# Loads of x and stores of y issued in one fixed order on SyncE's queue

## The chip, the cores and the metric

The kernel runs on one core of a Trainium2 chip. The metric is the device time of one execution in microseconds (us). Engines are named as in the profile: PE is TensorE, PEld its weight loads, DVE is VectorE, ACT is ScalarE, POOL is GpSimd, SP is SyncE. A name with q (SPq, ACTq, POOLq) is the sequencer of that engine, which among other things issues DMAs.

## What is computed

An autoencoder of sparse rows: `h = sigmoid(x @ w + b)` and `y = sigmoid(h @ w.T)`, all float32. x and y are 1024 x 10202, w is 10202 x 32, b has 32 values. x and y are 41.8 MB each, w is 1.3 MB, so nearly all of the 85 MB of traffic is x coming in and y going out.

## The kernel before, in words

The 1024 rows are cut into 8 tiles (t = 0 to 7) of 128 rows, one row on each partition. The 10202 columns are cut into five chunks of 2048 (c = 0 to 4; the last one is shifted back so that it ends at the last column). For each chunk PE first turns the 16 blocks of 128 x 128 of x (`turn`, line 401, transposes through the identity), DVE copies the turned blocks out of PSUM (`copy_round`, line 330), PE multiplies them with w and sums (`add`, line 408), and after the last chunk of a tile a small product adds the quarters (line 416) and ACT makes h (`hidden`, line 288). The second product (`decode`, line 426) takes h against the columns of w, and ACT writes sigmoid of it into `y_sb` (`probs`, line 275, two activations of 128 x 1024 for each chunk).

PE's program interleaves two tiles. In step (t, c) it turns chunk c of tile t, adds chunk c-1 of tile t, and decodes chunk c-1 of tile t-1; in step (t, 0) it adds chunk 4 of tile t-1 and decodes chunk 4 of tile t-2. After step (7, 4) come the rest of tile 6 and the five chunks of tile 7.

`x_sb` and `y_sb` hold two tiles each, so tile t uses the half t % 2 and tile t+2 takes it over. A tile is moved in two DMAs (`MOVES = [0, 3]`): move 0 is chunks 0 to 2 (24,576 bytes of each row, 3.1 MB), move 1 is chunks 3 and 4 (16,232 bytes of each row, 2.1 MB).

Loads. SP issues tile 0 in five DMAs (line 171), w in three among them (lines 180 to 183) and tile 1 in three (line 189). Then its loop (lines 173 to 177, DMA at line 167) waits until PE has turned the chunks of a move of tile t (`round_turned`) and issues the same move of tile t+2. The last two of these are for tile 7, below called load (7, 0) and load (7, 1).

Stores. ACT issues them itself, from within `probs`: after the first of the two activations of a chunk it calls `store` for the chunk before (lines 279 to 284). `store` (lines 243 to 258) issues a DMA if that chunk ended a move, so a store of move 0 goes out behind the first activation of chunk 3, and a store of move 1 behind the first activation of chunk 0 of the next tile. Tile 0 has one store more, its chunk 0 (line 248). Before it writes into a half of `y_sb` again, `probs` waits that the store of two tiles before has landed (line 262).

In tiles 3 and 5 POOL stores a strip of 2010 columns of move 1 (lines 234 to 239, DMA at line 217) in its own queue, with small loads (line 213) before and between; ACT then stores only the last 2048 columns. SP waits for all stores at the end (lines 190 to 197).

ACT also loads the bias, in its first DMA (line 301).

Of the kernel before, what the change touches and what calls it, by code (L numbers as in the profile page):

```python
# [5 lines left out]
def rec_autoencoder(nc: bass.Bass, x: bass.AP, w: bass.AP, b: bass.AP, y: bass.AP):  # L6
# [19 lines left out]
    TILES = ROWS // P  # L26
    BLOCKS = -(-V // P)
    ROUND = 4
    ROUNDS = BLOCKS // ROUND
# [37 lines left out]
    def chunk_cols(c):  # L67

        start = min(c * CHUNK, V - CHUNK)
        return slice(start, start + CHUNK)  # L70
# [5 lines left out]
    def move_stop(k):  # L76

        return CHUNKS if k + 1 == len(MOVES) else MOVES[k + 1]

    ctx = ExitStack()  # L80
    with ctx:
# [81 lines left out]
        @block.sync  # L163
        def _(sp):
            def load(t, parity, k):
                cols = move_cols(k)
                sp.dma_start(x_sb[:, parity, cols], x_tiles[t, :, cols]).then_inc(x_loaded[parity * len(MOVES) + k], 16)

            def load_first(c):
                cols = slice(c * CHUNK, min(V, (c + 1) * CHUNK))  # L170
                sp.dma_start(x_sb[:, 0, cols], x_tiles[0, :, cols]).then_inc(x_there(0, c, x_first), 16)  # L171

            def tile_step(t, parity):
                for k in range(len(MOVES)):
                    sp.wait_ge(round_turned, ROUNDS * t + move_stop(k) * CHUNK_ROUNDS)
                    load(t + 2, parity, k)

            load_first(0)
            load_first(1)
            sp.dma_start(w_part[:, 0:W_FIRST, :], w_rows[:, 0:W_FIRST, :]).then_inc(w_loaded, 16)  # L180
            load_first(2)
            sp.dma_start(w_part[:, W_FIRST:, :], w_rows[:, W_FIRST:, :]).then_inc(w_more_loaded, 16)  # L182
            sp.dma_start(w_sb[:, CHUNKS - 1, :, :].rearrange("p m d -> p (m d)"), w_end_rows  # L183
                         ).then_inc(w_end_loaded, 16)
            load_first(3)
            load_first(4)
            for chunks in SECOND:
                cols = slice(chunks.start * CHUNK, min(V, chunks.stop * CHUNK))
                sp.dma_start(x_sb[:, 1, cols], x_tiles[1, :, cols]).then_inc(x_there(1, chunks.start, x_second), 16)
            with sp.Fori(0, (TILES - 2) // 2) as i:  # L190
                for e in range(2):
                    tile_step(2 * i + e, e)
            sp.wait_ge(first_stored, 16)
            for each in stored:
                sp.wait_ge(each, 16 * TILES // 2)
            for n in range(len(WIDE_TILES)):
                sp.wait_ge(wide_stored[n], 16)
                sp.wait_ge(rest_stored[n], 16)
                sp.wait_ge(moved_ahead[n], 16)
                sp.wait_ge(moved_between[n], 16)  # L200
# [39 lines left out]

        @block.scalar
        def _(act):
            def store(t, parity, c):

                if t == 0 and c == 0:
                    cols = chunk_cols(0)
                    act.wait_ge(probs_ready, probs_done(0, 0))
                    act.dma_start(y_tiles[0, :, cols], y_sb[:, 0, cols]).then_inc(first_stored, 16)
                for k in range(len(MOVES)):
                    if c + 1 == move_stop(k):  # L250
                        cols = move_cols(k)
                        if t == 0 and cols.start == 0:
                            cols = slice(CHUNK, cols.stop)
                        if t in WIDE_TILES and cols.start == WIDE_COLS.start:
                            cols = slice(WIDE_COLS.stop, cols.stop)
                        act.wait_ge(probs_ready, probs_done(t, c))
                        act.dma_start(y_tiles[t, :, cols], y_sb[:, parity, cols]
                                      ).then_inc(stored[parity * len(MOVES) + k], 16)

            def probs(t, parity, c, uses, logits=logit_ps):  # L260
                if uses is not None and c in MOVES:
                    act.wait_ge(stored[parity * len(MOVES) + MOVES.index(c)], 16 * uses)
# [9 lines left out]
                for n, e in enumerate((1, 0) if c == CHUNKS - 1 else (0, 1)):  # L272
                    if n and c == CHUNKS - 1:
                        act.wait_ge(probs_ready, probs_done(t, c - 1))
                    nc.scalar.activation(cols[:, e * per:(e + 1) * per, :],  # L275
                                         logits[:, e * per * BANK:(e + 1) * per * BANK].rearrange(
                                             "p (g v) -> p g v", v=BANK),
                                         ACT.Sigmoid).then_inc(probs_ready, 1)
                    if n == 0 and (uses is not None or c or parity):

                        if c:
                            store(t, parity, c - 1)
                        else:
                            store(t - 1, 1 - parity, CHUNKS - 1)

            def hidden(t, parity):
                act.wait_ge(sum_ready, t + 1)
# [29 lines left out]
            probs(TILES - 2, 1 - last, CHUNKS - 1, TILES // 2 - 1)  # L317
            for c in range(CHUNKS):
                probs(TILES - 1, last, c, TILES // 2 - 1, logit_ps if c % 2 else work_ps)
            store(TILES - 1, last, CHUNKS - 1)  # L320

        @block.vector
        def _(dve):
# [178 lines left out]
```

## Time and profile before

Three runs took 206.75, 207.56 and 206.15 us, the median is 206.75. The profiled execution took 208.52 us in all; the span in its trace, from the first to the last instruction, is 206.7 us, and 1.8 us lie around it.

| | before |
|---|---|
| median of three runs | 206.75 us |
| profiled execution, whole | 208.52 us |
| its span | 206.7 us |
| PE, PEld, DVE busy | 178.0, 129.1, 107.0 us |
| ACT, POOL busy | 80.8, 7.2 us |
| bytes moved | 85.00 MB, mean 411 GB/s over the span |
| mean granted clock of PE | 0.96 |

The page gives the busy time of each engine and, for each DMA queue, the packets, the bytes, and the time that the packets took as a share of 16 DMA engines over the whole span. Queue q1 is SP's, q10 is ACT's, q0 is POOL's (software_dynamic), and q8 and q14 fetch instructions. A row of the windows view gives a stretch, its length, the busy time of PE, PEld, DVE, ACT and POOL with instruction counts, the granted clock of PE, the mean busy share of the 16 DMA engines and the rate. The share is a ratio of packet durations to time, so it can pass 1 a little where packets overlap. A row of the source view for a DMA gives how long its issue took in ns and when the first and last were issued; the row on landing gives the time from issue until the last of the 16 engines has done its part. A row of the timeline gives start, length, engine, line, operation, count, and in brackets how long the engine sat idle before it and for whom.

### The profile page before, as it was taken

The numbers are of one execution on the slowest core, as the hardware profiler recorded it, in microseconds if no ns is written. First come the engines' busy times: TensorE is split into PE (matmuls) and PEld (weight loads), VectorE is DVE, ScalarE is ACT, GpSimd is POOL, SyncE is SP. The second block draws the span as 40 slices with busy tenths as digits, with TensorE's granted clock in tenths as the row PEclk, the third lists the DMA queues.
The fourth block names the chain that finished last, engine by engine and source line by source line (L and its number), as shares of the span: only waits on it lengthen the run. The fifth ranks groups of instructions, "written<-read, shape, count | busy, mean of one in ns | idle before, by whom it ended". The sixth has DMA issues, their size and how long they took to land.

```text
span 206.7 us, 5501 instructions
## 1 busy us (share of the span) xinstructions
PE 178.0 (86%) x2272; PEld 129.1 (62%) x2272; DVE 107.0 (52%) x177; ACT 80.8 (39%) x91; POOL 7.2 (3%) x20
## 2 busy tenths in 40 slices
PE   7884999999999999999999999999988999764000
PEld 6774877767777677776677767777656777311000
DVE  0696896655566545665466654666545566100000
ACT  3000003333653345534455434544342554399200
POOL 5000000000000000000000400000003000000000
PEclk9998799999999999999999999999999999999755
DMA  6999999999999999999999999999999999899991
GB/s 220 419 409 429 431 431 445 397 430 436 425 426 440 428 428 438 425 431 428 438 427 428 431 431 418 419 419 442 403 430 430 414 418 404 368 434 425 456 416 82
DMA packets 6544, 85.00 MB, mean 411 GB/s; under 512 B 904, under 2 KB 904, under 8 KB 1928
## 3 DMA queue, kind: packets, MB, share of 16 engines
q1 hardware_dynamic: 3568, 43.10, 49.6%
q10 hardware_dynamic: 2456, 39.73, 45.2%
q0 software_dynamic: 512, 2.06, 2.6%
q8 instruction: 5, 0.08, 0.2%
q14 instruction: 3, 0.02, 0.0%
HBM read 43.10 MB, written 41.79 MB: 411 GB/s over the span
## 4 chain that ended last, share of the span: by engine, by line
PE 59%; DMA 23%; ACT 5%; issue 2%; SPq 2%; DVE 1%; DVEq 0%; ACTq 0%
PE work_ps L401 30%; DMA x_sb<-in_r_x_dram 23%; PE work_ps L408 14%; PE logit_ps L426 14%; ACT y_sb L275 5%; PE work_ps L416 1%; DVE turned L330 1%; SPq L171 1%; SPq L182 0%; DVE w_cols L340 0%; SPq L183 0%; SPq L180 0%; ACT h_sb L288 0%; DVE quarters L336 0%; DVE bias L364 0%
## 5 line engine op out<-in xcount | busy, mean ns | idle before, releaser
L330 DVE COPY turned<-work_ps 128x512 f32<-128x512 f32 x160 | 99.4, 682 | 67.9 <-PE work_ps L401 67.7
L401 PEld LDWEIGHTS work_ps<-ident,x_sb 128*128 128x128 f32 x640 | 78.4, 195 | 31.8 <-issue 26.4
L275 ACT ACTIVATE y_sb<-logit_ps 128x1024 f32<-128x1024 f32 x74 | 71.8, 1025 | 63.6 <-PE logit_ps L426 63.6
L401 PE MATMUL work_ps<-ident,x_sb 128*128 128x128 f32 x640 | 89.5, 289 | 5.6 <-DMA x_sb<-in_r_x_dram 5.5
L426 PE MATMUL logit_ps<-w_cols,h_sb 32*128 32x512 f32 x296 | 42.2, 640 | 2.4 <-ACT y_sb L275 2.4
L408 PE MATMUL work_ps<-turned,w_sb 128*32 128x128 f32 x1280 | 44.1, 279 | 0.0
L408 PEld LDWEIGHTS work_ps<-turned,w_sb 128*32 128x32 f32 x1280 | 33.1, 111 | 5.8 <-issue 1.1
L288 ACT ACTIVATE h_sb<-work_ps,bias 128x128 f32<-128x128 f32 x8 | 2.9, 368 | 45.2 <-PE work_ps L416 45.2
L426 PEld LDWEIGHTS logit_ps<-w_cols,h_sb 32*128 32x128 f32 x296 | 11.6, 182 | 11.1 <-issue 6.7
L217 POOL DMA_DIRECT2D out_dram<-y_sb x4 | 2.7, 672 | 149.9 <-ACT y_sb L275 149.9
L416 PEld LDWEIGHTS work_ps<-quarters,same_d 128*128 128x128 f32 x16 | 2.4, 188 | 6.0 <-DVE quarters L336 5.2
L275 ACT ACTIVATE y_sb<-work_ps 128x1024 f32<-128x1024 f32 x6 | 6.0, 1089 | 0.0
L340 DVE STREAM_TRANSPOSE w_cols<-w_sb 128x512 f32<-128x512 f32 x5 | 5.1, 1026 | 0.0
L426 PE MATMUL work_ps<-w_cols,h_sb 32*128 32x512 f32 x24 | 3.4, 638 | 1.9 <-ACT y_sb L275 1.4
L462 PE MATMUL work_ps<-ident 128*128 128x128 f32 x16 | 3.7, 424 | 1.5 <-POOL ident L221 1.5
L416 PE MATMUL work_ps<-quarters,same_d 128*128 128x128 f32 x16 | 3.9, 326 | 0.4 <-DVE quarters L336 0.4
L462 PEld LDWEIGHTS work_ps<-ident 128*128 128x128 f32 x16 | 3.3, 228 | 1.5 <-POOL ident L221 1.5
L336 DVE COPY quarters<-work_ps 128x128 f32<-128x128 f32 x8 | 2.3, 292 | 2.8 <-PE work_ps L408 2.1
L426 PEld LDWEIGHTS work_ps<-w_cols,h_sb 32*128 32x128 f32 x24 | 1.0, 182 | 3.7 <-ACT y_sb L275 3.0
L213 POOL DMA_DIRECT2D spare<-in_r_x_dram x4 | 2.4, 592 | 0.3 <-issue 0.3
L304 ACT ACT_TABLE_LOAD x1 | 1.3, 1283 | 2.7 <-issue 2.7
L227 POOL TENSOR_SCALAR_AFFINE_SELECT same_d<-same_d 128x128 f32<-128x128 f32 x4 | 1.2, 310 | 0.6
(14 smaller groups left out, 2.4 us busy)
## 6 DMA issues: line engine op xcount, KB each, us to landing
out_dram<-y_sb ACTq DMA_DIRECT2D x7, 3072.0 KB, 22.9
x_sb<-in_r_x_dram SPq DMA_DIRECT2D x6, 3072.0 KB, 25.0
x_sb<-in_r_x_dram SPq DMA_DIRECT2D x7, 2029.0 KB, 26.2
out_dram<-y_sb ACTq DMA_DIRECT2D x6, 2029.0 KB, 20.7
x_sb<-in_r_x_dram SPq DMA_DIRECT2D x5, 1024.0 KB, 10.0
out_dram<-y_sb ACTq DMA_DIRECT2D x3, 1024.0 KB, 17.0
x_sb<-in_r_x_dram SPq DMA_DIRECT2D x1, 2048.0 KB, 22.3
out_dram<-y_sb ACTq DMA_DIRECT2D x1, 2048.0 KB, 15.8
```

Source lines behind the costliest of these rows:

```text
L213: return nc.gpsimd.dma_start(spare[0:rows, col:col + 8].rearrange("p (a b) -> p a b", b=4)[:, :, 0:2], x_tiles[0, 0:rows, 0:8].rearrange(" ...
L217: return nc.gpsimd.dma_start(y_tiles[t, rows, WIDE_COLS], y_sb[rows, t % 2, WIDE_COLS], max_dma_last_dim=4 * HALF)
L275: nc.scalar.activation(cols[:, e * per:(e + 1) * per, :], logits[:, e * per * BANK:(e + 1) * per * BANK].rearrange("p (g v) -> p g v", v=B ...
L288: nc.scalar.activation(h_sb[:, parity, :], sum_ps[:, P:2 * P], ACT.Sigmoid, bias=bias[:, 0:1]).then_inc(h_ready, 1)
L330: nc.vector.tensor_copy(turned[:, slot, :], bank[:, :]).then_inc(round_copied, 1)
L336: nc.vector.tensor_copy(quarters[:, :], sum_ps[:, 0:P]).then_inc(quarters_copied, 1)
L340: nc.vector.transpose(w_cols[:, c, :].rearrange("k (i m) -> k m i", i=D), w_sb[:, c, :, :]).then_inc(w_cols_ready, 1)
L401: ins = nc.tensor.transpose(bank[:, j * P:(j + 1) * P], blocks[:, m, :], ident[:, :])
L408: ins = nc.tensor.matmul(sum_ps[j * D:(j + 1) * D, 0:P], w_sb[:, c, r % CHUNK_ROUNDS * ROUND + j, :], turned[:, (parity * ROUNDS + r) % TU ...
L416: nc.tensor.matmul(sum_ps[:, P:2 * P], same_d[:, :], quarters[:, :], start=True, stop=True).then_inc(sum_ready, 1)
L426: ins = nc.tensor.matmul(logits[:, g * BANK:(g + 1) * BANK], h_sb[at, parity, :], w_cols[at, c, :], start=True, stop=True)
L462: nc.tensor.transpose(turn_ps[0][:, 0:P], ident[:, :], ident[:, :])
```

## The change

The stores leave ACT's program. SP issues them, in one straight list without a loop: the two loads of tile 2, the store of chunk 0 of tile 0, and then for each t from 1 to 8 the load of move 0 of tile t+2 (while there is one), the store of move 0 of tile t-1, the load of move 1 of tile t+2, the store of move 1 of tile t-1. Each load still waits for `round_turned`. Each store waits for `probs_ready` of the last chunk of its move, both activations. The DMAs have the same shapes, and POOL's strip stays. ACT issues the bias alone.

```diff
--- before.py
+++ after.py
@@ -170,10 +170,20 @@
                 cols = slice(c * CHUNK, min(V, (c + 1) * CHUNK))
                 sp.dma_start(x_sb[:, 0, cols], x_tiles[0, :, cols]).then_inc(x_there(0, c, x_first), 16)
 
-            def tile_step(t, parity):
-                for k in range(len(MOVES)):
-                    sp.wait_ge(round_turned, ROUNDS * t + move_stop(k) * CHUNK_ROUNDS)
-                    load(t + 2, parity, k)
+            def store(t, k):
+
+                cols = move_cols(k)
+                if t == 0 and k == 0:
+                    cols = slice(CHUNK, cols.stop)
+                if t in WIDE_TILES and cols.start == WIDE_COLS.start:
+                    cols = slice(WIDE_COLS.stop, cols.stop)
+                sp.wait_ge(probs_ready, probs_done(t, move_stop(k) - 1))
+                sp.dma_start(y_tiles[t, :, cols], y_sb[:, t % 2, cols]).then_inc(stored[t % 2 * len(MOVES) + k], 16)
+
+            def reload(t, k):
+
+                sp.wait_ge(round_turned, ROUNDS * t + move_stop(k) * CHUNK_ROUNDS)
+                load(t + 2, t % 2, k)
 
             load_first(0)
             load_first(1)
@@ -187,9 +197,18 @@
             for chunks in SECOND:
                 cols = slice(chunks.start * CHUNK, min(V, chunks.stop * CHUNK))
                 sp.dma_start(x_sb[:, 1, cols], x_tiles[1, :, cols]).then_inc(x_there(1, chunks.start, x_second), 16)
-            with sp.Fori(0, (TILES - 2) // 2) as i:
-                for e in range(2):
-                    tile_step(2 * i + e, e)
+
+            for k in range(len(MOVES)):
+                reload(0, k)
+            sp.wait_ge(probs_ready, probs_done(0, 0))
+            sp.dma_start(y_tiles[0, :, chunk_cols(0)], y_sb[:, 0, chunk_cols(0)]).then_inc(first_stored, 16)
+            for t in range(1, TILES + 1):
+                if t < TILES - 2:
+                    reload(t, 0)
+                store(t - 1, 0)
+                if t < TILES - 2:
+                    reload(t, 1)
+                store(t - 1, 1)
             sp.wait_ge(first_stored, 16)
             for each in stored:
                 sp.wait_ge(each, 16 * TILES // 2)
@@ -240,23 +259,6 @@
 
         @block.scalar
         def _(act):
-            def store(t, parity, c):
-
-                if t == 0 and c == 0:
-                    cols = chunk_cols(0)
-                    act.wait_ge(probs_ready, probs_done(0, 0))
-                    act.dma_start(y_tiles[0, :, cols], y_sb[:, 0, cols]).then_inc(first_stored, 16)
-                for k in range(len(MOVES)):
-                    if c + 1 == move_stop(k):
-                        cols = move_cols(k)
-                        if t == 0 and cols.start == 0:
-                            cols = slice(CHUNK, cols.stop)
-                        if t in WIDE_TILES and cols.start == WIDE_COLS.start:
-                            cols = slice(WIDE_COLS.stop, cols.stop)
-                        act.wait_ge(probs_ready, probs_done(t, c))
-                        act.dma_start(y_tiles[t, :, cols], y_sb[:, parity, cols]
-                                      ).then_inc(stored[parity * len(MOVES) + k], 16)
-
             def probs(t, parity, c, uses, logits=logit_ps):
                 if uses is not None and c in MOVES:
                     act.wait_ge(stored[parity * len(MOVES) + MOVES.index(c)], 16 * uses)
@@ -276,12 +278,6 @@
                                          logits[:, e * per * BANK:(e + 1) * per * BANK].rearrange(
                                              "p (g v) -> p g v", v=BANK),
                                          ACT.Sigmoid).then_inc(probs_ready, 1)
-                    if n == 0 and (uses is not None or c or parity):
-
-                        if c:
-                            store(t, parity, c - 1)
-                        else:
-                            store(t - 1, 1 - parity, CHUNKS - 1)
 
             def hidden(t, parity):
                 act.wait_ge(sum_ready, t + 1)
@@ -317,7 +313,6 @@
             probs(TILES - 2, 1 - last, CHUNKS - 1, TILES // 2 - 1)
             for c in range(CHUNKS):
                 probs(TILES - 1, last, c, TILES // 2 - 1, logit_ps if c % 2 else work_ps)
-            store(TILES - 1, last, CHUNKS - 1)
 
         @block.vector
         def _(dve):
```


## Rows read from the trace of the kernel before

**Rows 1.** the page, its first part and its DMA queues

```profile
PE 178.0 (86%) x2272; PEld 129.1 (62%) x2272; DVE 107.0 (52%) x177; ACT 80.8 (39%) x91; POOL 7.2 (3%) x20
...
q1 hardware_dynamic: 3568, 43.10, 49.6%
q10 hardware_dynamic: 2456, 39.73, 45.2%
q0 software_dynamic: 512, 2.06, 2.6%
```

**Rows 2.** windows of the core, last columns DMA share, GB/s

```profile
5.00:35.00 30.00, 25.21 (x322) 20.81 (x322) 23.11 (x38) 1.12 (x2) 0.00 (x0) 0.94 1.03 428
45.00:105.00 60.00, 60.00 (x790) 43.45 (x778) 35.29 (x60) 27.92 (x31) 0.00 (x0) 1.00 1.01 431
105.00:170.00 65.00, 63.82 (x843) 46.15 (x842) 37.31 (x62) 29.08 (x33) 4.36 (x7) 1.00 1.00 422
174.00:176.00 2.00, 2.00 (x41) 1.70 (x40) 2.00 (x4) 1.02 (x2) 0.00 (x0) 1.00 0.90 377
176.00:178.00 2.00, 2.00 (x48) 1.13 (x40) 0.17 (x1) 0.64 (x1) 0.00 (x0) 1.00 0.74 299
180.00:200.00 20.00, 6.62 (x50) 1.89 (x42) 0.00 (x0) 11.36 (x13) 0.00 (x0) 0.84 1.01 430
202.00:203.00 1.00, 0.00 (x0) 0.00 (x0) 0.00 (x0) 0.00 (x0) 0.00 (x0) 0.50 0.50 211
203.00:204.00 1.00, 0.00 (x0) 0.00 (x0) 0.00 (x0) 0.00 (x0) 0.00 (x0) 0.50 0.12 49
204.00:205.00 1.00, 0.00 (x0) 0.00 (x0) 0.00 (x0) 0.00 (x0) 0.00 (x0) 0.50 0.08 32
```

**Rows 3.** stores by source line 257, last six, and one issue's timeline row

```profile
L257 ACTq DMA_DIRECT2D out_dram<-y_sb x1: 338/338/338, 154.6 to 154.6; - x1
DMA to landing us min/median/max: 24.6/24.6/24.6
...
L257 ACTq DMA_DIRECT2D out_dram<-y_sb x1: 338/338/338, 164.7 to 164.7; - x1
DMA to landing us min/median/max: 17.0/17.0/17.0
...
L257 ACTq DMA_DIRECT2D out_dram<-y_sb x1: 338/338/338, 177.4 to 177.4; - x1
DMA to landing us min/median/max: 11.6/11.6/11.6
...
L257 ACTq DMA_DIRECT2D out_dram<-y_sb x3: 338/338/339, 183.2 to 192.3; - x3
DMA to landing us min/median/max: 10.7/12.6/13.8
...
188.67 0.34 ACTq L257 DMA_DIRECT2D out_dram<-y_sb  x1
```

**Rows 4.** loads by source line 167 (last two), then line 171

```profile
L167 SPq DMA_DIRECT2D x_sb<-in_r_x_dram x2: 333/333/333, 122.6 to 131.0; - x2
DMA to landing us min/median/max: 32.8/34.7/36.5
...
DMA to landing us min/median/max: 5.1/10.0/15.9
```

**Rows 5.** timeline of PE: turns of tile 7 that need its two loads

```profile
155.65 2.29 PE L401 MATMUL work_ps<-ident,x_sb 128*128 128x128 f32 x16 [1.18 <-DMA x_sb<-in_r_x_dram]
...
168.72 1.51 PE L401 MATMUL work_ps<-ident,x_sb 128*128 128x128 f32 x11
```

**Rows 6.** timeline of ACT, probabilities of tile 6, chunks 2 and 3

```profile
173.08 1.94 ACT L275 ACTIVATE y_sb<-logit_ps 128x1024 f32<-128x1024 f32 x2 [2.29 <-PE logit_ps L426]
177.36 1.02 ACT L275 ACTIVATE y_sb<-logit_ps 128x1024 f32<-128x1024 f32 x1 [2.34 <-PE logit_ps L426]
```

**Rows 7.** waits of SyncE's queue, whole span

```profile
SPq L167 <- PE work_ps L401: 115.8, 12, 12.5
```

## Prediction

> **What bounds the kernel now.** I read the page first. PE is busy for 178.0 of 206.7 us, DVE and the rest for far less, and the packets of queues q1, q10 and q0 took 49.6, 45.2 and 2.6% of 16 engines' span, together 97.4% [rows 1]. So the DMA engines are fuller than PE, and the next view has to say when they are not full. The windows say that: from 5 to 35 us (loads on q1 alone) they are full at 428 GB/s, from 45 to 105 us (loads and stores on two queues) at 431, from 105 to 170 us at 422, from 180 to 200 us (stores on q10 alone) at 430. Shares below one stand only in the stretch from 174 to 178 us (0.90 and 0.74), where 0.10 x 2 + 0.26 x 2 = 0.7 us of mean DMA time is lost, and in the drain: 0.50, 0.12 and 0.08 from 202 to 205 us [rows 2]. One of 16 engines is 0.0625, so in the last two microseconds one or two engines work on and the others have ended. The end belongs to the slowest engine, and a mean share does not show whether that one ever paused.
>
> The landings do, as a DMA has landed when its slowest engine has. Issue plus time to landing gives for the last six stores 154.6 + 24.6 = 179.2, 164.7 + 17.0 = 181.7, 177.4 + 11.6 = 189.0, 183.2 + 10.7 = 193.9, 188.7 + 12.6 = 201.3 and 192.3 + 13.8 = 206.1 us [rows 3] (the last three issues are one group there, with 188.67 in its own row; paired in order of issue, as one queue lands its DMAs). From 181.7 on the steps are 7.3, 4.9, 7.4 and 4.8 us. A move 0 gives each engine 8 rows of 24,576 bytes, so 7.3 us is 27 GB/s, times 16 431 GB/s, the full rate of the windows. The steps therefore contain no pause. The store of move 0 of tile 6 was issued at 177.4, 4.3 us before the slowest engine had finished the one before it. **The pause of 0.7 us in the mean belongs to the faster engines, and the slowest engine was busy through it.** That is why I don't count it as gain.
>
> **The change, part by part.** (1) Issue time. 17 stores cost ACT's queue 0.34 us each (338 ns, rows 3), 5.8 us in all. On ACT they cost nothing now: chunk 2 of tile 6 without an issue takes 1.94 us for two activations, and at chunk 3, with an issue beside the first, that one takes the same 1.02 us [rows 6]. On SP the 5.8 us are hidden by its waits for PE, 115.8 us in 12 waits [rows 7]. If SP had no such idle time, each issue would set back the next load by 0.34 us. The Trainium skill speaks against the change here: in "DMA: Bandwidth & Descriptors", section "Issuing engines are not separate DMA queues", issuing from several engines saves sequencer time and nothing else, so by that rule giving it up can only cost. By rule the sum is 0 to +5.8 us, by the row on SP's idle time it is 0, and I take 0.
>
> (2) Earlier stores. A store waited for the first activation of the next chunk, now for both of its own. For (6, 0), the activations end at 173.08 + 1.94 = 175.0 us, the old issue stood behind 177.36 [rows 6]: 2.3 us earlier. For the slowest engine this adds to a queue that is 6.7 us long then (181.7 - 175.0), so it gains nothing. The faster engines fill their 0.7 us and end by as much sooner, but the last landing at 206.1 is not theirs. Bounds: 0 (the slowest engine does the same bytes) and -0.7 us (it speeds up as the others shift their load). I take -0.3, nearer the first because of the unbroken steps, and not 0 because an engine that shares memory with the others may end a little sooner once they have ended.
>
> (3) Order of work on each DMA engine. Two queues shared it, now it is one list. The total on an engine stays, so the landings can be counted back from 181.7, which is the end of everything up to the store of tile 5. Behind load (7, 1) the list has store (4, 1) with 4.85 us, (5, 0) with 7.35, (5, 1) with a third of a move 0's bytes, 2.45, and POOL's strip with up to the same again. Load (7, 1) lands at 181.7 - 14.65 = 167.0, or 164.6 with the strip, and load (7, 0) 4.85 + 7.35 = 12.2 us before it, at 154.8 or 152.4. Now they land at 122.6 + 32.8 = 155.4 and 131.0 + 36.5 = 167.5 [rows 4]. PE turned them at 155.65, after a wait of 1.18 us, and at 168.72 [rows 5]. So the wait shrinks by 0.6 to 1.2 us and (7, 1) is in time even so. This shifts PE and ACT by as much, which lands on the same full queue: 0 for the end. Late next would be the half of `y_sb` that tile 6 overwrites: store (4, 0) lands just ahead of load (7, 1), at 159.8 to 162.2, with ACT there two chunk steps of 177.36 - 173.08 = 4.3 us before 173.08 [rows 6], at 164.5, or 1 us sooner without PE's wait: a margin of 1.3 to 4.7 us.
>
> (4) New waits on SP. Behind the wait for a store stands a load. Store (t-1, 0) needs the decode of step (t, 3) and two activations; the load behind it needs the turns of step (t, 4), which end later or with them. Store (t-1, 1) is ready in step (t+1, 0), two steps before the next load can be. No load is held up by more than the second activation's tail: 0.
>
> (5) Direction. One queue now changes between load and store about 21 times (ten loads alternate with ten stores). Before shows no such change in one queue. From below, consecutive DMAs of one direction join without a gap (the steps above): 0. From above, a lone DMA: the first load of tile 0, 1.05 MB, lands after 5.1 us [rows 4], of which 1.05 / 0.428 = 2.4 are data, so 2.7 us each and 57 us in all if each change drained the engine. A gain is not excluded either: 422 GB/s in the late stretch of two mixed queues against 431 in the earlier one [rows 2] is 1.4 us over 65 us. I take 0, by the joins inside one queue and because mixing two directions on one engine already runs at 431.
>
> Sum: 0 (issue) - 0.3 (earlier stores) + 0 (order) + 0 (waits) + 0 (direction) = -0.3 us. Against the profiled execution, 208.5 becomes 208.2 and its span 206.7 becomes 206.4. The median of the runs is 1.8 us below the profiled time and equals the span, so for the median: 206.75 - 0.3 = **206.4 us**.
>
> **The rivals.** *Faster: the slowest engine is slow because of the two queues.* Then one list evens the engines out and the end moves towards the mean. Engine time left between 202 and 205 us is 0.50 + 0.12 + 0.08 = 0.7 us [rows 2], so an even end lies at 202.7, and with the 0.7 us of the pause filled at 202.0; the last landing, at 206.1, stands up to 1.1 us behind the last window with work in it (205), so the case gives 202.8 to 203.8 us when the engines come out even, and up to 205 when they do so in part. For it: the rate falls late in the mixed stretch. Against: the uneven drain goes on unchanged through four stores on one queue. The same skill page, section "Latency and other measured facts", guesses that two of the engines are slower because of POOL's descriptor rings, which this change leaves. The trace shows late engines, not which or why; by that rule no time comes back.
>
> *Slower: each change of direction inside one queue leaves a gap.* Its place is every engine, about 21 times. It decides at once, as the engines have no spare time: 0.1 us each is +2.1 us and passes 1%; 0.1 to 0.2 us gives 208.5 to 210.6, I say 209. For it: nothing of the kind has been measured in one queue. Against: the joins of equal direction and the even mix on two queues.
>
> *The loads of tile 7 come late.* If loads of the last tiles lose the half share that a queue of their own gave them, PE waits at 155.65. To reach the end this must use up the 6.7 us by which store (6, 0) precedes the slowest engine: a delay of 9 us would give 208.7. Part 3 puts the landing earlier, not later.
>
> *The change does not do what it says:* SP, held by one wait, issues stores no earlier than ACT did. Then 206.7.
>
> **How the numbers follow.** The forecast, nothing to speak of, 0.60 (its own range 205.5 to 207.4); evener engines 0.19; gaps 0.13; late loads 0.03; no effect 0.05. A change of 1% is about what a measurement of this kernel tells from none. Faster by over 1% (below 204.7) takes 0.17 of the second case and 0.02 of the first: 0.19. Slower by over 1% (above 208.8) takes 0.09 of the gaps, 0.01 of the late loads, and 0.02 of the first case for what I have not seen: 0.12. The rest is 0.69. The range goes down to 203.4, which takes in most of the faster case, and up to 208.8, which takes in the smallest gaps; left out are 0.04 below and 0.12 above.
>
> **What would show it.** In the changed trace: q10 carries a handful of packets and q1 about 95%; no window between 172 and 180 us has a share below 0.95; the last stores' landings still step by 7.3 and 4.9 us up to about 206; PE's wait at tile 7 is below 1.2 us. Rates below 425 GB/s in windows from 45 to 170 us would show gaps. A drain without 0.12 and 0.08 at its end would show evener engines, and the forecast wrong.

## The result

Over 20 runs each the median of the changed kernel was 208.06 us (207.25 to 208.68) and that of the kernel before 207.25 us (206.09 to 208.83). The ratio is 1.0043, interval 1.0026 to 1.0060: within 1%, but 0.4% slower and clear of noise. (Ratios, here and below, leave out the few slow executions, and can differ by about 0.2% from the ratio of the two medians.) The forecast was 206.4 us, a small gain. The profiled execution of the changed kernel took 208.26 us with a span of 206.5 us.

The page of the changed kernel shows that the stores went where they should: q1 carries everything that the two hardware queues [rows 1] carried, q10 is left with the bias.

```profile
q1 hardware_dynamic: 6016, 82.83, 95.3%
q10 hardware_dynamic: 8, 0.00, 0.0%
PE 75%; DMA 7%; ACT 5%; DVE 2%; issue 2%; SPq 1%; ACTq 0%; DVEq 0%
```

The last line is from the chain of waits: DMA was 23% of it before and is 7% now, because PE no longer waits for a load of tile 7. That chain is of the engines' instructions; it tells nothing of the DMA engines' last microseconds, which set the end.

The windows of the changed kernel (columns as in [rows 2]):

```profile
5.00:35.00 30.00, 25.30 (x323) 21.50 (x324) 23.52 (x38) 1.33 (x3) 0.00 (x0) 0.94 1.03 428
45.00:105.00 60.00, 60.00 (x790) 43.39 (x782) 35.31 (x59) 27.92 (x31) 0.00 (x0) 1.00 1.01 429
105.00:170.00 65.00, 65.00 (x870) 47.26 (x866) 38.58 (x65) 29.86 (x33) 4.37 (x7) 1.00 1.00 423
172.00:180.00 8.00, 6.39 (x100) 4.05 (x99) 2.78 (x5) 4.01 (x6) 0.00 (x0) 1.00 1.01 427
202.00:203.00 1.00, 0.00 (x0) 0.00 (x0) 0.00 (x0) 0.00 (x0) 0.00 (x0) 0.50 0.46 195
203.00:204.00 1.00, 0.00 (x0) 0.00 (x0) 0.00 (x0) 0.00 (x0) 0.00 (x0) 0.50 0.19 81
204.00:205.00 1.00, 0.00 (x0) 0.00 (x0) 0.00 (x0) 0.00 (x0) 0.00 (x0) 0.50 0.08 32
```

Against [rows 2]: the long stretches run at 428, 429 and 423 GB/s instead of 428, 431 and 422, and from 172 to 180 us the engines are full (1.01). And still the drain is as long as before: 0.46, 0.19 and 0.08. From 203 to 204 us, 0.19 is three of 16 engines. The stores of move 0 and 1 of tile 6 and of tile 7 by source line, issue and then time to landing:

```profile
L181 SPq DMA_DIRECT2D out_dram<-y_sb x1: 332/332/332, 173.6 to 173.6; - x1
DMA to landing us min/median/max: 15.2/15.2/15.2
...
L181 SPq DMA_DIRECT2D out_dram<-y_sb x1: 332/332/332, 181.7 to 181.7; - x1
DMA to landing us min/median/max: 11.9/11.9/11.9
...
L181 SPq DMA_DIRECT2D out_dram<-y_sb x1: 332/332/332, 187.2 to 187.2; - x1
DMA to landing us min/median/max: 13.8/13.8/13.8
...
L181 SPq DMA_DIRECT2D out_dram<-y_sb x1: 332/332/332, 190.9 to 190.9; - x1
DMA to landing us min/median/max: 15.0/15.0/15.0
```

They land at 188.8, 193.6, 201.0 and 205.9 us: steps of 4.8, 7.4 and 4.9 us, without a pause as in [rows 3]. Issued 3.8 us earlier, the store of move 0 of tile 6 landed 0.2 us earlier. So in both traces the slowest engine has work without a pause to the end, and an earlier issue doesn't bring its end forward. In this pair of traces the two ends differ by 0.2 us (206.1 and 205.9). The pair doesn't show the 0.4% at all; the next section's first run shows why.

### The profile page after: what moved, and what is told of

Same layout as the page of the kernel before. It is cut to its first block, busy times and chain, and to the rows that moved or that the text cites. A ratio compares the mean times of both kernels' runs of the same rounds, so it can differ in the third digit from the quotient of the medians.

```text
span 206.5 us, 5456 instructions
## 1 busy us (share of the span) xinstructions
PE 177.6 (86%) x2272; PEld 129.3 (63%) x2272; DVE 107.3 (52%) x177; ACT 80.8 (39%) x91; POOL 7.2 (3%) x20
## 4 chain that ended last, share of the span: by engine, by line
PE 75%; DMA 7%; ACT 5%; DVE 2%; issue 2%; SPq 1%; ACTq 0%; DVEq 0%
PE work_ps L396 37%; PE logit_ps L421 18%; PE work_ps L403 17%; DMA x_sb<-in_r_x_dram 7%; ACT y_sb L277 5%; PE work_ps L411 2%; DVE turned L325 1%; DVE w_cols L335 1%; SPq L171 1%; ACTq L81 0%; SPq L193 0%; SPq L192 0%; SPq L190 0%; ACT h_sb L284 0%; DVE quarters L331 0%
## 5 line engine op out<-in xcount | busy, mean ns | idle before, releaser
L396 PEld LDWEIGHTS work_ps<-ident,x_sb 128*128 128x128 f32 x640 | 79.5, 196 | 30.2 <-issue 24.7
L403 PE MATMUL work_ps<-turned,w_sb 128*32 128x128 f32 x1280 | 43.2, 276 | 0.0
L403 PEld LDWEIGHTS work_ps<-turned,w_sb 128*32 128x32 f32 x1280 | 32.5, 109 | 5.7 <-issue 1.1
```

The lines of the kernel that those rows point to most:

```text
L396: ins = nc.tensor.transpose(bank[:, j * P:(j + 1) * P], blocks[:, m, :], ident[:, :])
L403: ins = nc.tensor.matmul(sum_ps[j * D:(j + 1) * D, 0:P], w_sb[:, c, r % CHUNK_ROUNDS * ROUND + j, :], turned[:, (parity * ROUNDS + r) % TU ...
```

## The experiments

All ratios are against runs of the kernel before on the same chip, measured beside them. The question was first which part costs: the single queue, the earlier stores, or their order.

### Noise, and a second trace of before

No edit.

> The kernel before, once more, as the measure of what two equal kernels differ by and for a second trace of it. Both theories: ratio 1.000 within 0.002. The profiled execution of before was on the high side of its own runs (208.52 against a median of 207.25 us), that of after at its median (208.26 against 208.06). If so, this trace ends 0.5 to 1.3 us sooner than the first one of before, and should show where: theory A (the slowest DMA engine has less work to do in two queues) expects the landings of the last four stores still 7.3 and 4.9 us apart, all of them sooner; a rival (PE and ACT were the late ones) expects the last issues sooner.

Measured: 206.85 us, ratio 0.9989 (0.9959 to 1.0020). The profiled execution took 206.49 us, 2 us less than the first one of before. Its windows:

```profile
172.00:180.00 8.00, 6.42 (x97) 4.05 (x96) 2.77 (x5) 4.01 (x6) 0.00 (x0) 1.00 1.00 422
202.00:203.00 1.00, 0.00 (x0) 0.00 (x0) 0.00 (x0) 0.00 (x0) 0.00 (x0) 0.50 0.19 81
203.00:204.00 1.00, 0.00 (x0) 0.00 (x0) 0.00 (x0) 0.00 (x0) 0.00 (x0) 0.50 0.00 0
```

The pause of 0.7 us on which a part of the prediction rested is not there: the share from 172 to 180 us is 1.00, and nothing is left after 203 us. (A landing is told up to 1.1 us behind the last window with work in it, as 206.1 against 205 in [rows 2] and [rows 3].) Its last issue came at 190.95 us instead of 192.34, as PE did not wait at tile 7, and the last landing at 204.1 instead of 206.1. Both expectations came true at once, the landings sooner and the issues sooner, so they don't say which was the cause. An earlier landing does. The store of move 1 of tile 5, the last ahead of the four in [rows 3], landed at 163.3 + 16.4 = 179.7 us:

```profile
L257 ACTq DMA_DIRECT2D out_dram<-y_sb x1: 338/338/338, 163.3 to 163.3; - x1
DMA to landing us min/median/max: 16.4/16.4/16.4
```

In the first trace it was 181.7 [rows 3]. The slowest engine was thus 2.0 us ahead before the last four stores, and from there to the end both traces take the same 24.4 us. The pause, and how late the last engine ends, differ from one execution to the next. The changed kernel's trace stands at its median, the first trace of before stood 1.3 us above its own; that hides the difference between the two.

### Queue, time of issue, order

The changed kernel differs from before in three ways: one queue, stores issued 2 to 4 us earlier (the last three 1.5 us), and an order in which a store stands between the two loads of a tile (load, store, load, store; "alternating"). By its issue times the kernel before has the order load, load, store, store ("paired"), in two queues. The first runs take queue and time apart.

One queue, late stores, paired order:

```diff
-                sp.wait_ge(probs_ready, probs_done(t, move_stop(k) - 1))
+                last = t == TILES - 1 and move_stop(k) == CHUNKS
+                sp.wait_ge(probs_ready, probs_done(t, move_stop(k) - 1) + (0 if last else 1))
...
-            sp.wait_ge(probs_ready, probs_done(0, 0))
-            sp.dma_start(y_tiles[0, :, chunk_cols(0)], y_sb[:, 0, chunk_cols(0)]).then_inc(first_stored, 16)
             for t in range(1, TILES + 1):
                 if t < TILES - 2:
                     reload(t, 0)
-                store(t - 1, 0)
+                if t == 1:
+                    sp.wait_ge(probs_ready, probs_done(0, 0) + 1)
+                    sp.dma_start(y_tiles[0, :, chunk_cols(0)], y_sb[:, 0, chunk_cols(0)]).then_inc(first_stored, 16)
                 if t < TILES - 2:
                     reload(t, 1)
+                store(t - 1, 0)
                 store(t - 1, 1)
```

The store of chunk 0 of tile 0 also moves, behind the first load of tile 3.

> One queue as in the changed kernel, but every store is issued only when the kernel before would have issued it (behind the first activation of the next chunk), and the loads first where both are ready, so the order of issue is that of before. Theory A, one queue costs the 0.4%: ratio to before 1.003 to 1.007, as the changed kernel. Theory B, the earlier stores cost it by taking their turn ahead of a load: 1.000 within 0.002.

Measured 207.19 us, 0.9998 (0.9973 to 1.0023). Again, on another chip:

> One queue with the issue times and order of before, once more. Theory O: ratio 0.998 to 1.002. Theory Q: 1.002 to 1.005, the first 0.9998 (0.9973 to 1.0023) being the low end of its noise.

Measured 207.14 us, 0.9983 (0.9955 to 1.0010). One queue as such, in this order, costs this kernel nothing beyond the interval; theory A fell. In the first of these traces ScalarE waited twice for a store to land, which it does not do in before, and the end did not suffer:

```profile
ACT y_sb L279 <- DMA out_dram<-y_sb: 6.3, 2, 3.6
```

Two queues, early stores: in `probs` on ScalarE,

```diff
-                    if n == 0 and (uses is not None or c or parity):
-                        if c:
-                            store(t, parity, c - 1)
-                        else:
-                            store(t - 1, 1 - parity, CHUNKS - 1)
+                store(t, parity, c)
...
-            store(TILES - 1, last, CHUNKS - 1)
```

> Two queues as before, but ACT issues each store as soon as both activations of its own chunk are done, 2 to 4 us earlier than before, as the changed kernel does. Theory A (one queue costs): ratio 0.997 to 1.001. Theory B (early stores cost): 1.003 to 1.006.

Measured 208.67 us, 1.0063 (1.0031 to 1.0095), as theory B said. But its trace shows another way to lose the time than the changed kernel's. PE's timeline (one row), ScalarE's last two issues, and the window of the tail:

```profile
134.85 3.67 PE L395 MATMUL work_ps<-ident,x_sb 128*128 128x128 f32 x16 [3.22 <-DMA x_sb<-in_r_x_dram]
```

```profile
192.28 0.34 ACTq L257 DMA_DIRECT2D out_dram<-y_sb  x1
196.60 0.34 ACTq L257 DMA_DIRECT2D out_dram<-y_sb  x1
```

```profile
180.00:200.00 20.00, 8.53 (x86) 3.01 (x82) 0.29 (x1) 13.51 (x15) 0.00 (x0) 0.88 0.91 389
```

The load of move 0 of tile 6, issued at 99.8 us, took 34.9 us to land; in the first trace of before, issued at 101.1, it took 29.4. So it landed 4.2 us later though it was issued 1.3 us sooner, and the stores issued earlier in the other queue are the likely reason. PE waited 3.22 us for it, everything behind it was late, the last store left at 196.6 us instead of 190.9 to 192.3, and the DMA engines ran at 0.91 from 180 to 200 us. Here the slowest engine did pause: the store of move 0 of tile 7 left at 192.28 us and landed 8.0 us behind the one before it, where it is 7.3 to 7.4 in the other traces with strips. In the changed kernel PE does not wait at tile 7 and its last store left at 190.9 us. So in this trace of two queues early stores went with a late load; the changed kernel's traces show no such wait. By issue times this form alternates too (a store at 129.44 us, the load of move 1 of tile 7 at 129.72), so it doesn't part time from order.

What is left is the order. The changed kernel again, and the same with one change, the paired order:

```diff
                 if t < TILES - 2:
                     reload(t, 0)
-                store(t - 1, 0)
-                if t < TILES - 2:
                     reload(t, 1)
+                store(t - 1, 0)
                 store(t - 1, 1)
```

> The changed kernel once more. Ratio to before 1.003 to 1.006, as measured first. Its second trace: if three DMA engines end 2 to 3 us behind the median one again (205.0, 205.1 and 205.9 us against 202.9 in the first trace; in the second trace of before 203.4, 204.0 and 204.1 against 202.4), the cost sits on single engines; if the whole drain is late, it is the rate of all of them.

> The changed kernel with one change: for each tile both loads are issued before both stores (load, load, store, store in place of load, store, load, store); stores still as early as their own activations allow, so a store of move 0 moves by 0.4 us and a load of move 1 stands one DMA further ahead in the queue. The form with late stores and this order measured 0.9998 (0.9973 to 1.0023). Theory O (the order costs): 1.000 within 0.002. Theory T (the early issue costs): 1.003 to 1.006.

Measured side by side: the changed kernel 207.74 us (207.25 to 208.31), 1.0031 (1.0006 to 1.0056); paired 207.25 us (206.69 to 208.13), 1.0017 (0.9992 to 1.0042). Half a microsecond between them, which their ratios don't separate. Compared directly, twelve executions against twelve, taken as independent, the means differ by 0.40 us with a standard error of 0.15, a 95% interval of 0.1 to 0.7 us. Nothing but the order differs in this pair: the two DMAs that change places are issued 0.4 us apart. Two more runs close the square, alternating order with late stores (only the waits of the first diff above, and one activation more for the store of chunk 0), and paired with early ones again:

```diff
-                sp.wait_ge(probs_ready, probs_done(t, move_stop(k) - 1))
+                last = t == TILES - 1 and move_stop(k) == CHUNKS
+                sp.wait_ge(probs_ready, probs_done(t, move_stop(k) - 1) + (0 if last else 1))
...
-            sp.wait_ge(probs_ready, probs_done(0, 0))
+            sp.wait_ge(probs_ready, probs_done(0, 0) + 1)
```

> The changed kernel's order (load, store, load, store in one queue) with stores issued as late as before issued them. Theory O (the order leaves some engines behind): ratio 1.003 to 1.005, and after 203 us some three engines still at work, as in both traces of the changed kernel (shares 0.19 and 0.27 from 203 to 204 us). Theory T (early issue): 0.998 to 1.001, and at most one engine there, as in the forms with paired order (0.04).

> Paired order (load, load, store, store) with early stores, once more; first 1.0017 (0.9992 to 1.0042). Theory O: 0.999 to 1.002. Theory T: 1.003 to 1.005.

Measured: 208.00 us, 1.0056 (1.0018 to 1.0094), and 207.61 us, 1.0027 (0.9992 to 1.0062). Both rest on six executions, and both fell outside what was expected: the first above theory O's 1.005, the second between O's 1.002 and T's 1.003.

| one queue | early stores | late stores |
|---|---|---|
| alternating | 1.0043, 1.0031 | 1.0056 |
| paired | 1.0017, 1.0027 | 0.9998, 0.9983 |

All three alternating values have intervals above 1, none of the four paired ones has. Going down a column takes away 0.15% (early, mean 1.0037 against 1.0022) and 0.65% (late, 1.0056 against 0.9991). Going across changes sign: +0.2% and -0.3%. So the order is the better supported cause, and the time of issue may have a small part in the paired form. The late column is the less clean one: a load that stands behind a late store is itself issued late (the last load at 133.09 us, in the changed kernel at 130.93), though in that trace PE waits for no load after 30 us. The clean pair gives the order 0.1 to 0.7 us of the 0.8 us. The paired early form is still 0.2% above before, within its intervals, and that rest is not attributed.

When does an engine fall behind? The landing of the store of move 1 of tile 5, and the last landing:

| trace | tile 5, move 1 | last |
|---|---|---|
| before, twice | 181.7, 179.7 | 206.1, 204.1 |
| alternating early, twice | 181.5, 181.0 | 205.9, 205.4 |
| alternating late | 181.8 | 206.1 |
| paired late, twice | 180.8, 180.2 | 205.2, 204.5 |
| paired early, twice | 180.7, 180.6 | 205.1, 205.0 |

The row of the changed kernel's first trace (rounding takes 0.1 us off its sum):

```profile
L181 SPq DMA_DIRECT2D out_dram<-y_sb x1: 333/333/333, 161.2 to 161.2; - x1
DMA to landing us min/median/max: 20.2/20.2/20.2
```

All nine traces take 24.3 to 24.4 us between the two, which is two moves of each kind at 7.3 and 4.9 us without a pause. What sets the forms apart has happened by 181 us, in the stretch of mixed loads and stores, and not in the drain. Of the one-queue traces the three alternating ones end at 205.4 to 206.1 and the four paired ones at 204.5 to 205.2, without overlap; but the two traces of one and the same kernel before are 2.0 us apart.

The drain, from 203 us on, in the alternating forms (second trace of the changed kernel, then the late form):

```profile
203.00:204.00 1.00, 0.00 (x0) 0.00 (x0) 0.00 (x0) 0.00 (x0) 0.00 (x0) 0.50 0.27 114
204.00:205.00 1.00, 0.00 (x0) 0.00 (x0) 0.00 (x0) 0.00 (x0) 0.00 (x0) 0.50 0.04 16
```

```profile
203.00:204.00 1.00, 0.00 (x0) 0.00 (x0) 0.00 (x0) 0.00 (x0) 0.00 (x0) 0.50 0.12 49
204.00:205.00 1.00, 0.00 (x0) 0.00 (x0) 0.00 (x0) 0.00 (x0) 0.00 (x0) 0.50 0.04 16
205.00:206.50 1.50, 0.00 (x0) 0.00 (x0) 0.00 (x0) 0.00 (x0) 0.00 (x0) 0.50 0.03 11
```

and in the paired ones (late, late again, early, early again):

```profile
203.00:204.00 1.00, 0.00 (x0) 0.00 (x0) 0.00 (x0) 0.00 (x0) 0.00 (x0) 0.50 0.04 16
```

```profile
203.00:204.00 1.00, 0.00 (x0) 0.00 (x0) 0.00 (x0) 0.00 (x0) 0.00 (x0) 0.50 0.04 16
```

```profile
203.00:204.00 1.00, 0.00 (x0) 0.00 (x0) 0.00 (x0) 0.00 (x0) 0.00 (x0) 0.50 0.04 16
```

```profile
203.00:204.00 1.00, 0.00 (x0) 0.00 (x0) 0.00 (x0) 0.00 (x0) 0.00 (x0) 0.50 0.12 49
```

With 0.06 for one engine, both traces of the changed kernel have three to four engines at work after 203 us (0.19, 0.27), three paired ones have one at most (0.04), the fourth two (0.12). The late alternating form was expected to show three; it has about two (0.12), no more than the fourth paired one, and a last one that works until after 205 us. So the expectation of three engines missed, and the number of late engines doesn't part the orders; the last landings above do so better.

### The strips by POOL

POOL's strips of tiles 3 and 5 are cut to leave two DMA engines out. Without them (`WIDE_TILES = []`), ScalarE or SyncE stores all of move 1:

> Before, without POOL's strips of tiles 3 and 5: ScalarE stores the whole of move 1 there too, all bytes still move. The strips are cut so that 14 of 16 engines take 9 rows each and two take none, which relieves those two by 8 rows of 8040 bytes, 2.4 us, in each of the two tiles. If the slowest engines are among those, the kernel gets 1 to 3 us slower (ratio 1.005 to 1.015); if not, 0.998 to 1.002.

> The changed kernel without POOL's strips. Theory R (in one queue the relief no longer meets the engines that lag, which is the 0.4%): no change against the changed kernel, ratio to before 1.002 to 1.006, and the form of before without strips equal to it. Rival: the strips help both alike, then this is as far above the changed kernel as before without strips is above before.

Measured: 209.55 us, 1.0117 (1.0076 to 1.0157), and 209.81 us, 1.0130 (1.0090 to 1.0171). Windows of the drain, before without strips, then the changed kernel without:

```profile
202.00:203.00 1.00, 0.00 (x0) 0.00 (x0) 0.00 (x0) 0.00 (x0) 0.00 (x0) 0.50 0.04 16
204.00:205.00 1.00, 0.00 (x0) 0.00 (x0) 0.00 (x0) 0.00 (x0) 0.00 (x0) 0.50 0.08 32
205.00:206.50 1.50, 0.00 (x0) 0.00 (x0) 0.00 (x0) 0.00 (x0) 0.00 (x0) 0.50 0.05 22
```

```profile
202.00:203.00 1.00, 0.00 (x0) 0.00 (x0) 0.00 (x0) 0.00 (x0) 0.00 (x0) 0.50 0.27 114
204.00:205.00 1.00, 0.00 (x0) 0.00 (x0) 0.00 (x0) 0.00 (x0) 0.00 (x0) 0.50 0.04 16
205.00:206.50 1.50, 0.00 (x0) 0.00 (x0) 0.00 (x0) 0.00 (x0) 0.00 (x0) 0.50 0.08 32
```

Without strips one engine alone sets the end: last landings at 207.3 and 207.5 us, the next engine at 202.4 and 203.6. In that state the two kernels are 0.3 us apart. The strips take 2.7 us off before and 2.1 off the changed kernel (from 209.55 to 206.90 and from 209.81 to 207.74 us, measured side by side), so the relief meets the same engine in one queue too, and the theory that it no longer does is wrong. What differs is the group behind: at 202 us before has 0.04 left, the changed kernel 0.27, four engines. That with the strips in place the slowest engine comes close to that group, and the group then counts, is an argument from these two pairs; which engine ends last is in no view.

If the slowest engine were still alone, a third strip would help. The kernel before with strips in tiles 1, 3 and 5:

```diff
-    WIDE_TILES = [3, 5]
+    WIDE_TILES = [1, 3, 5]
...
-    AHEAD = [5, 6]
-    BETWEEN = [11, 10]
+    AHEAD = [5, 5, 6]
+    BETWEEN = [11, 11, 10]
...
-        spare = sb("spare", [P, 32])
+        spare = sb("spare", [P, 48])
```

> The kernel before with a third strip by POOL, in tile 1, which gives two engines 2.4 us less and the other fourteen 0.3 us more. Theory L (the lagging engine alone sets the end; without strips it ends at 207.3 us with the median at 201.7, with two at 204.1 to 206.1): ratio 0.993 to 0.998 if it is among the two relieved. Rival (with two strips the end is already that of several engines, or the rate as a whole): 0.999 to 1.003.

Measured 208.64 us, 1.0089 (1.0062 to 1.0116): slower than both theories allowed. The drain, in an execution of 207.62 us, faster than the median:

```profile
202.00:203.00 1.00, 0.00 (x0) 0.00 (x0) 0.00 (x0) 0.00 (x0) 0.00 (x0) 0.50 0.58 244
203.00:204.00 1.00, 0.00 (x0) 0.00 (x0) 0.00 (x0) 0.00 (x0) 0.00 (x0) 0.50 0.34 146
```

More than half the engines (0.58) work after 202 us and five (0.34) after 203: it looks as if the third strip gives the others more than it takes from the slowest. Of none, two and three strips, two are the fastest.

### The moves alone

To see a queue without PE, instruction fetches and strips, a kernel that computes nothing loads the 16 moves of x into three slots and stores 16 moves out of a constant tile. It leaves out all arithmetic. One queue:

```diff
+            for at in range(0, len(steps), GROUP):
+                for t, k in steps[at:at + GROUP]:
+                    load(sp, t, k)
+                if not TWO_QUEUES:
+                    for t, k in steps[at:at + GROUP]:
+                        store(sp, t, k)
```

with GROUP = 1; in the two-queue form SyncE issues the loads and ScalarE the stores.

> No computation: SyncE alone loads the 16 moves of x and stores 16 moves of y out of a constant tile, alternately, in one queue: 83.6 MB and 31 changes of direction. At 430 GB/s that is 194.4 us, with 4 us around it 198 to 200. If a change of direction costs an engine 0.1 us, 3 us more than the two-queue form; if it costs nothing, the same within 0.5 us.

> The same moves without computation, loads on SyncE's queue and stores on ScalarE's. 198 to 200 us. Theory A (one queue costs by itself) expects it 0.8 us or more below the one-queue form, the rival (the cost arises only beside the computation, or from the order) the same within 0.5 us.

Measured 215.3 us (215.07 to 215.71) and 200.91 us (200.31 to 201.27). The comparison was unfair: SyncE began at 11.5 us in the first, when the constant tile was filled, and at 0.7 us in the second. With that wait in the two-queue form as well (`sp.wait_ge(filled, 1)` ahead of the loads):

> The moves without computation in two queues, but the loads wait for the constant tile as the stores do, so that both queues start where the one-queue form starts (11.5 us; the first two-queue form began its loads at 0.7 us, which made up 10.8 of the 14.4 us between the two). If one queue costs nothing by itself: 215.3 us within 0.5. If it costs what is left of the difference: 211 to 212 us.

Measured 211.89 us (211.68 to 212.07). One queue costs the bare moves 3.4 us, by two forms measured on different chips (3.2 with a repeat of the one-queue form on a third, below). The windows of the one-queue form, then of the two-queue form with the same start (columns: DVE and POOL busy, clock, DMA share, GB/s):

```profile
20.00:30.00 10.00, 0.00 (x0) 0.00 (x0) 1.00 0.99 403
30.00:105.00 75.00, 0.00 (x0) 0.00 (x0) 1.00 1.00 428
105.00:180.00 75.00, 0.00 (x0) 0.00 (x0) 1.00 1.01 430
210.00:211.00 1.00, 0.00 (x0) 0.00 (x0) 1.00 0.15 65
211.00:212.00 1.00, 0.00 (x0) 0.00 (x0) 1.00 0.08 32
```

```profile
20.00:30.00 10.00, 0.00 (x0) 0.00 (x0) 1.00 1.00 425
30.00:105.00 75.00, 0.00 (x0) 0.00 (x0) 1.00 1.00 429
105.00:180.00 75.00, 0.00 (x0) 0.00 (x0) 1.00 1.00 430
209.00:210.00 1.00, 0.00 (x0) 0.00 (x0) 1.00 0.00 0
```

The long stretches have the same rate, 428 to 430. The one-queue form is slow in its first ten or so microseconds of full work (403 GB/s against 425, 0.5 us over these ten) and then ends on two engines (0.15, 0.08), 2.8 and 3.5 us behind the median engine by their last landings (212.4 and 213.2 against 209.6). The two-queue form has its last engine 1.2 us behind (209.6 against 208.5). The Trainium skill, "DMA: Bandwidth & Descriptors", section "Issuing engines are not separate DMA queues", says that DMAs from several engines share the same 16 DMA engines and that issuing from more than one saves only sequencer time. In the bare moves the second queue was worth 3.4 us of 215. Whether that is more than sequencer time is not shown. The mean share (0.99 to 1.01 in the three long windows) says that the engines as a group did not run dry, but not that no single one did, and SyncE's issues were far from small there (last section). In the kernel itself, in paired order, the second queue was worth nothing.

The same bytes in 80 DMAs of one chunk each, with 79 changes of direction or 15:

> No computation, one queue, cut into 80 DMAs of one chunk each, load and store alternately: 79 changes of direction. If a change costs 0.03 us or more, it is 2 us or more above the grouped form of the same DMAs; if nothing, the same within 0.5 us. Rows of 8 KB instead of 16 to 24 KB make both slower than the forms with whole moves, by 309/302 at most, 4 us.

> The same 80 DMAs in one queue, ten loads and then ten stores at a time: 15 changes of direction in place of 79. See the form that alternates: equal within 0.5 us if a change costs nothing, 2 us or more below it if a change costs 0.03 us.

Measured 216.51 us (216.10 to 216.74) with 79 changes and 217.39 us (217.07 to 217.44) with 15. More changes were 0.9 us faster, which neither expectation allowed for. A gap of 0.03 us at each change would have made them 2 us slower, so in these moves a gap of that size is ruled out.

Last, the whole moves in pairs (GROUP = 2) and again singly:

> No computation, one queue, but two loads and then the two stores of a tile (load, load, store, store) in place of load, store, load, store; the same 32 DMAs. Theory O (the alternation makes engines lag): near the two-queue form's 211.9 us, below 213.5, with no engine more than 2 us behind the median. Theory Q (a single queue does): 215.3 us within 0.7, and one or two engines 2.5 to 3.5 us behind.

> The alternating form of the moves once more, beside the one in pairs. Both theories: 215.3 us within 0.4, and again two engines some 3 us behind the median.

Measured 214.55 us (214.18 to 214.82) and 215.13 us (214.82 to 215.29). The pairs save 0.6 us, about what the order does in the kernel, and stay 2.7 us above two queues: between theory O, which wanted them below 213.5, and theory Q, which wanted them at 214.6 or more. By the last landings in the trace, one engine ends 2.4 us behind the median in the paired form, and four end 1.2 to 2.8 us behind in the single one, where two had been expected: more engines fall behind in the alternating order. Most of what one queue costs the bare moves is thus not the order, and that part does not appear in the kernel.

## Why the prediction was wrong

The time lay inside the range (208.06 in 203.4 to 208.8) and inside "within 1%", to which the text gave 0.69. It lay above the 205.5 to 207.4 of the forecast case itself, and below the 208.5 of the rival of gaps. The forecast was a gain of 0.3 us and the kernel lost 0.8 us. Half a microsecond of the miss in time is the base: 206.75 us of three runs became 207.25 of twenty.

By its own steps:

- What bounds the kernel. Right: the DMA engines, and the end is that of the slowest, busy without a pause. Taking strips away moved the end by 2.1 to 2.7 us, an issue 3.8 us earlier by no more than 0.2.
- Step 1, issue time 0. No run speaks against it. In the paired late form all 17 stores go out on SyncE at no cost.
- Step 2, earlier stores -0.3 us. A term that was mis-sized, and perhaps mis-signed. The stretch from 172 to 180 us is full in the changed kernel (1.01), but so it is in the second trace of before (1.00). I had read the pause from an execution 1.3 us above the median. No pair of runs shows a gain from early stores: in one queue early against late is +0.3% in paired order and -0.2% in alternating order, the first just at the edge of its intervals, the second within them. The first reason in the prediction, that the slowest engine gains nothing, fits the landings: it takes 24.4 us for the last four stores in both kernels.
- Step 3, order 0. **This is the step that failed.** "The total on an engine stays" was taken to mean that the last landing stays. The landings of the last loads came as counted: load (7, 0) at 151.4, one below the bracket of 152.4 to 154.8, (7, 1) at 165.2 in 164.6 to 167.0, and PE's wait at tile 7 was gone. But the total on an engine is not all that sets its end. With the same DMAs in one queue, alternating order measured 0.3 to 0.6% above before and paired order -0.2 to +0.3%, the clean pair 0.40 us apart (0.1 to 0.7), and by the store of move 1 of tile 5 the slowest engine was behind already (181.0 to 181.8 us against 180.2 to 180.8).
- Step 4, new waits 0. Right: the last load was issued at 130.93 us, against 131.0 before [rows 4].
- Step 5, direction 0. The bare moves support it: 79 changes were faster than 15. The rival of gaps had the right sign without its mechanism being seen. Its sign in the prediction, a rate below 425 GB/s from 45 to 170 us, did come (423 from 105 us on), but the kernel before has 422 there [rows 2], so it was no sign of anything.
- The rivals: "evener engines" did not come; the drain kept its length. "Late loads" came only in the two-queue form with early stores, which was 0.6% slower.

**What stays open.** Why an engine falls behind when a store stands between two loads was not found; no view names the engine of a packet. Nor why one queue costs the bare moves 3 us and the kernel in paired order nothing. By the clean pair, about half of the 0.8 us has no cause shown. The page lists five instruction fetches of 16 KB on q8 (0.08 MB) in every trace of the kernel, in both orders alike; they may make one engine late, but don't part the orders, and no run tests them. By their ratios the orders in the early column are only 0.15% apart, within the intervals. No form measured beat the kernel before by more than noise; the one nearest to it is one queue, paired, late (0.9998 and 0.9983).

## What to carry to other kernels

Where DMA engines are full, read the drain of the last microseconds one by one and compare it with 1/16: the end is that of the slowest engine, and what is saved in issue or in the mean is not saved there. Then follow the landings of the stores backwards to see when that engine fell behind. Take more than one trace of such a kernel before counting on a pause of less than a microsecond. When stores and loads are put into one queue, try the loads of a tile together ahead of its stores, and measure that against two queues.

## What the runs showed of the hardware

A queue with many DMAs outstanding can hold up the engine that issues. In the one-queue moves the first nine issues took 0.38 to 0.76 us each, the tenth, a store that waits for no semaphore, 9.57 us. Of the later ones most took 4 to 6 us each, about the time of a move, two took 17.9 and 17.4 us and two 0.8 to 0.9 (SyncE's timeline):

```profile
16.01 0.49 SPq L32 DMA_DIRECT2D x_sb<-in_r_x_dram  x1
16.54 9.57 SPq L36 DMA_DIRECT2D out_dram<-y_sb  x1
26.15 4.78 SPq L32 DMA_DIRECT2D x_sb<-in_r_x_dram  x1
```

In the changed kernel the six loads that SyncE issues straight behind a store took 0.43 to 1.03 us instead of 0.33, the last one longest; whether that is the same thing, no run shows:

```profile
130.93 1.03 SPq L167 DMA_DIRECT2D x_sb<-in_r_x_dram  x1
```

The rest has been said: the second queue was worth 3.4 us to bare moves of 24 and 16 KB rows, and 79 changes of direction cost no more than 15.
